# A graph network's front: VectorE's one-hots with the chunks innermost, and Q by halves of the nodes

### What is the reference?

```python
h = jnp.maximum(_layernorm(x, axis=-1), 0.0)
q = (h @ Wq + bq).reshape(N, H, HEAD)
k = (h @ Wk + bk).reshape(N, H, HEAD)
v = (h @ Wv + bv).reshape(N, H, HEAD)
scores = jnp.einsum('nhd,mhd->nhm', q, k) / np.sqrt(HEAD)
adj = jnp.zeros((N, N), jnp.float32).at[edge_index[0], edge_index[1]].set(1.0)
scores = jnp.where(adj[:, None, :] == 0, -1000000000.0, scores)
attn = jax.nn.softmax(scores, axis=1)
```

### Which lines change?

VectorE's destination one-hots get a tensor of their own, dst_own, in which a group's four chunks lie innermost (4 values of 2 bytes next to each other, 128 times). The compare then reads a prepared iota_own of the same layout, made by GpSimd, and the counting products read their weights from dst_own with a stride of 4 values. ScalarE's chunks stay contiguous, in a smaller one_dst. Each column tile of Q is made in two halves of 256 nodes: the first half of tile 0 stands ahead of the fourth transposes, those of tiles 1 to 3 right behind them, the second halves between the groups. The blank products between the transposes are 2, 2, 0 instead of 2, 4, 2 after tiles 1 to 3. The fourth tile is transposed into bank 4.

```diff
+    OWN = UN - ACT_CHUNKS
+    dst_own = place("dst_own", [P, RING // UN, P, OWN], F16, rVZ)
-    one_dst = place("one_dst", [P, RING, P], F16, rVZ)
+    one_dst = place("one_dst", [P, RING // UN * ACT_CHUNKS, P], F16, rVZ + RING // UN * OWN * P * 2)
+    iota_own = place("iota_own", [P, P, OWN], F16, rEP + 2 * MAT + 1024)
...
+        def first_bank(t):
+            return (4, 5, 6, 4)[t]
...
-            gp.wait_ge(consts, 4)
+            gp.iota(iota_own[:], pattern=[[1, P], [0, OWN]], base=0, channel_multiplier=0,
+                    allow_small_or_imprecise_dtypes=True).then_inc(consts, 1)
+            gp.wait_ge(consts, 5)
...
-                    slot = g * UN + (first % RING + UN - ACT_CHUNKS)
+                    slot = g * ACT_CHUNKS
...
-                    own = UN - ACT_CHUNKS
-                    chunks, slots = bass.ds(g * UN + first, own), bass.ds(g * UN + first % RING, own)
-                    nc.vector.tensor_tensor(one_dst[:, slots, :],
-                                            iota_n[:, 0:P].unsqueeze(1).to_broadcast([P, own, P]),
-                                            inner_dst[:, chunks].unsqueeze(2).to_broadcast([P, own, P]), ALU.is_equal)
+                    nc.vector.tensor_tensor(dst_own[:, bass.ds(g, 1)].squeeze(1), iota_own[:],
+                                            inner_dst[:, bass.ds(g * UN + first, OWN)].unsqueeze(1)
+                                            .to_broadcast([P, P, OWN]), ALU.is_equal)
...
-                    for s in range(g * UN % RING, g * UN % RING + UN):
-                        last = nc.tensor.matmul(ps[:, 7, 0:HALF], one_dst[:, s, :], one_src[:, s, :],
+                    turn = g % (RING // UN)
+                    for s in range(UN):
+                        dst = dst_own[:, turn, :, s] if s < OWN else one_dst[:, turn * ACT_CHUNKS + s - OWN, :]
+                        last = nc.tensor.matmul(ps[:, 7, 0:HALF], dst, one_src[:, turn * UN + s, :],
                                                 start=False, stop=False, skip_group_check=True)
...
-            for t, fill in enumerate((0, 2, 4, 2)):
+            def query_half(j, half):
+
+                n = slice(half * HN, (half + 1) * HN)
+                pe.wait_ge(T_made, 2 * (half + 1))
+                for k in range(DT):
+                    last = nc.tensor.matmul(ps[:, j, n], w_q[:, k, col(j)], T_sb[:, k, n], start=k == 0, stop=k == DT - 1)
+                if half:
+                    last.then_inc(q_done, 1)
+
+            for t, fill in enumerate((0, 2, 2, 0)):
+                if t == NT - 1:
+                    pe.wait_ge(raw_in["q"], 16)
+                    query_half(0, 0)
                 pe.wait_ge(ln_out, ln_out_no(LN0, t))
                 pe.wait_ge(consts, 4)
-                transposes(t, t)
+                transposes(first_bank(t), t)
                 blank(fill)
-            pe.wait_ge(T_made, NT)
-            pe.wait_ge(raw_in["q"], 16)
+            for j in range(1, PAIRS):
+                query_half(j, 0)
             groups = 0
             for j, ready in enumerate((1, 1, 2, 2)):
-                plain_columns_tile(j, j, w_q, q_done)
+                query_half(j, 1)
                 count_groups(groups, ready)
                 groups += ready
```

More of the change, by code:

```diff
@@ L606, in whole_T @@
                 act.wait_ge(tr_done, tr_no(T0, t))
-                nc.scalar.activation(T_sb[:, :, t * P:(t + 1) * P], ps[:, t, :].rearrange("p (k n) -> p k n", k=DT),
+                nc.scalar.activation(T_sb[:, :, t * P:(t + 1) * P],
+                                     ps[:, first_bank(t), :].rearrange("p (k n) -> p k n", k=DT),
                                      ACT.Copy).then_inc(T_made, 1)
@@ L827, in _ @@
             v.wait_ge(onehot_act, 1)
-            v.wait_ge(consts, 4)
+            v.wait_ge(consts, 5)
             def packed_one_hots(first, count):
```

### Where does the old version spend its time?

The page is one execution under the profiler, slowest core; times in us unless marked ns, Lnnn a source line. Parts: engine busy times, 40 slices in busy tenths (PEclk is TensorE's granted clock), DMA queues, the critical chain, the costliest instruction groups (busy, mean ns, idle before and its releaser), DMA issues.

```text
span 460.2 us, 5938 instructions
## 1 busy us (share of the span) xinstructions
PE 450.0 (98%) x2108; PEld 328.2 (71%) x2108; DVE 307.8 (67%) x559; ACT 190.8 (41%) x266; POOL 158.0 (34%) x107
## 2 busy tenths in 40 slices
PE   8999999999999999899999999999999999999997
PEld 3455544444469888678878888888888888888766
DVE  5999869999997998844857638143445327133865
ACT  5898735565034430441623262234303431227240
POOL 5000033442115682462244444244314444344100
PEclk9999999999999999899999999999999999999999
DMA  8780004900000853253020232123222232020002
GB/s 277 146 322 1 0 2 112 163 1 0 1 1 1 197 186 121 47 147 107 0 93 11 88 126 84 60 91 115 91 93 89 95 115 93 0 91 1 0 1 91
DMA packets 24202, 37.48 MB, mean 81 GB/s; under 512 B 5744, under 2 KB 6256, under 8 KB 24176
## 3 DMA queue, kind: packets, MB, share of 16 engines
q1 hardware_dynamic: 21728, 32.80, 21.3%
q0 software_dynamic: 2160, 4.19, 5.3%
q10 hardware_dynamic: 288, 0.13, 0.1%
HBM read 36.07 MB, written 1.05 MB: 81 GB/s over the span
## 4 chain that ended last, share of the span: by engine, by line
PE 81%; DVE 12%; ACT 2%; issue 2%; DVEq 1%; DMA 1%; POOL 0%
PE ps L1270 17%; PE ps L1272 17%; PE ps L1271 17%; PE ps L1343 4%; PE ps L1299 3%; PE ps L1298 3%; PE ps L1332 3%; DVE e_sb L399 2%; PE ps L1420 2%; PE ps L1325 2%; DVE rsum L957 1%; PE ps L1442 1%; DVE one_src L846 1%; DVE stats L772 1%; PE ps L1283 1%
## 5 line engine op out<-in xcount | busy, mean ns | idle before, releaser
L481 POOL TENSOR_TENSOR w_lo<-w_stage,w_hi 128x1024 fp32r<-128x1024 f32 x21 | 52.0, 2476 | 134.5 <-ACT w_hi L569 124.7
L569 ACT ACTIVATE w_hi<-w_stage 128x2048 fp32r<-128x2048 f32 x22 | 42.0, 1909 | 53.4 <-PE ps L1272 53.4
L482 POOL TENSOR_TENSOR w_lo<-w_stage,w_hi 128x1024 fp32r<-128x1024 f32 x21 | 54.8, 2608 | 0.0
L1270 PE MATMUL ps<-w_hi,hid_hi 128*128 128x512 f32 x112 | 43.6, 389 | 0.0
L1271 PE MATMUL ps<-w_lo,hid_hi 128*128 128x512 f32 x112 | 43.6, 389 | 0.0
L1272 PE MATMUL ps<-w_hi,hid_lo 128*128 128x512 f32 x112 | 43.6, 389 | 0.0
L1270 PE MATMUL ps<-T_hi,w_hi 128*128 128x512 f32 (+1 forms) x108 | 39.3, 364 | 0.0
L1272 PE MATMUL ps<-T_hi,w_lo 128*128 128x512 f32 (+1 forms) x108 | 38.6, 358 | 0.0
L1271 PE MATMUL ps<-T_lo,w_hi 128*128 128x512 f32 (+1 forms) x108 | 38.6, 357 | 0.0
L505 POOL TENSOR_TENSOR rstd<-vareps,scalars 128x1 f32<-128x1 f32 x24 | 16.3, 680 | 62.0 <-DVE vareps L774 62.0
L1170 DVE TENSOR_SCALAR tmp<-ps,bl 128x512 f32<-128x512 f32 x16 | 12.0, 749 | 38.2 <-ACT hid_hi L723 38.1
(11 more groups left out here) (236 smaller groups left out, 1036.4 us busy)
## 6 DMA issues: line engine op xcount, KB each, us to landing
w_stage<-in_L_gnn_Wr SPq DMA_DIRECT2D x8, 1024.0 KB, 5.1
w_stage<-in_L_gnn_Wl SPq DMA_DIRECT2D x8, 1024.0 KB, 5.3
w_stage<-in_L_gnn_W SPq DMA_DIRECT2D x5, 1024.0 KB, 5.7
x_sb<-in_x SPq DMA_DIRECT2D x4, 256.0 KB, 3.7
w_q<-in_L_gnn_Wq SPq DMA_DIRECT2D x1, 1024.0 KB, 8.0
w_k<-in_L_gnn_Wk SPq DMA_DIRECT2D x1, 1024.0 KB, 10.2
w_v<-in_L_gnn_Wv SPq DMA_DIRECT2D x1, 1024.0 KB, 5.9
w_o<-in_L_gnn_Wo SPq DMA_DIRECT2D x1, 1024.0 KB, 10.8
```

Source lines behind the costliest of these rows:

```text
L481: gp.tensor_tensor(w_lo[h][:, 0:2], stage[s][:, 0:2], f32(w_hi[h][:, 0:2]), ALU.subtract)
L482: gp.tensor_tensor(w_lo[h][:, 2:4], stage[s][:, 2:4], f32(w_hi[h][:, 2:4]), ALU.subtract)\
L569: nc.scalar.activation(w_hi[home(u)][:], stage[u % 2][:], ACT.Copy).then_inc(hi_made, 1)
L1270: nc.tensor.matmul(goal, a_hi, b_hi, start=start, stop=False, **kw)
```

### What were the times without the change?

| what | value |
|---|---|
| time, median of 3 runs | 461.87 us (461.79 to 461.9) |
| the profiled execution's own time | 462.0 us |
| its span | 460.2 us |
| PE busy | 450.0 us (98%) |
| PEld (weight loads) busy | 328.2 us (71%) |
| DVE busy | 307.8 us (67%) |
| ACT busy | 190.8 us (41%) |
| granted TensorE clock, mean | 0.996 |

### What happened to the run time?

About level: a run takes 0.19% less time than it did.

The changed kernel takes 461.18 us (median of 20 runs, 460.45 to 461.7), the kernel before 461.92 us (20 runs, 461.68 to 462.78): a ratio of 0.9981, 95% interval 0.9974 to 0.9987. That is 0.74 us less in medians. The changed kernel's runs differ more from each other: the middle half of them lies within 0.8 us, that of the kernel before within 0.2 us, with a few stragglers in both.

What follows compares the result with a forecast made beforehand. TensorE bounds the counting; ScalarE's ct_hi then ends last, at 55.9 instead of 56.55 us, though the counts come about 1.2 us earlier. That gains 0.6 us: 461.2 us predicted, range 459.9 to 462.6 us.

Steps and rivals of the forecast that it cites:

- The failed step: VectorE's one-hot compare (675 ns, 16 times): some tenths of a microsecond faster each, worth only the last group's 0.19 us wait.
- VectorE keep pace: Counting: VectorE keeps pace with a nearly gapless TensorE; the last group waited 0.19 us for it.
- The step that held: End of counting: ScalarE reaches ct_hi 1.0 us later, out of 1.62 us slack, at 55.9 us, and ends last.
- the forecast 1.4: ScalarE's one-hots: they start 1.4 us later, as ScalarE copies the fourth tile first.
- The term that was taken from one row: Front, start of Q: w_q lands at about 2.59 + 8.0 = 10.6 us; products of Q end 1.0 us earlier.
- winning back all of the 0.42 us: ScalarE's one-hots: the 0.42 us lost waiting for a free slot of the ring is no longer lost.
- The way to the slower side: TensorE's 64 one_dst loads, stride 8 bytes: if each 0.06 us slower than its hiding product, 464.5 us; slower by over 0.2%: 0.22.

### Why the prediction of 461.2 us was right, though one of its steps was not

**The main cause.** The gain of 0.74 us comes from two parts that pay in full only together. As Q is made by halves of the nodes, TensorE begins it before the fourth tile is transposed and copied, and VectorE's compare got cheap enough that the one-hots of the last group come early too. With the layout alone the kernel took 461.59 us (0.44 us less than 462.03), with the halves of Q alone 462.21 us (no gain), with both 461.18 against 461.92 us.

**The failed step: the cheaper compare was said to be worth only the 0.19 us for which the last group had waited.** That is the wait of the kernel before, where TensorE's products of Q ended later. With the halves but the old compare the same wait grew to 1.60 us and took the whole gain. VectorE's and TensorE's paths ended together, so each part's worth had to be taken with the other one in place: there the compare is worth the 0.74 us gained with both, and up to 0.9 us if the 0.18 us that the halves alone seemed to lose (462.21 less 462.03, within the noise) are counted. The prediction had VectorE keep pace and no term for its one-hots; with the change in place the last group still waits 0.69 us for them. In the profiled execution TensorE began K 1.9 us earlier (29.41 for 31.31 us), but the counts were there only 1.4 us earlier (VectorE read them at 52.97 instead of 54.35 us).

**What the compare saved and what arrived.** It fell from 675 to 424 ns, by 0.25 us in each of 16 groups. Over the first four groups VectorE came 1.0 us ahead (its fifth compare started at 20.27 instead of 21.29 us). Over the next eleven it took 29.07 us instead of 29.19 us: nearly nothing. The same first steps, 3.13, 2.77 and 2.76 us, stand in the kernel with the layout alone, where no slot of the ring was late. In the old layout one operand of the compare is repeated in the innermost dimension, in the new one both have adjacent values there. From the Trainium skill's page "VectorE: DVE Perf Modes", sections "What auto-detection actually checks" and "Side-by-side: where the cycles go for N=2048 bf16": the engine takes two elements per cycle when every tensor has 16 bits and a step of one. An estimate from the cycle counts of the second section, for 512 elements, is 698 ns in the slow mode and 431 ns in the fast one, and the trace comes within 4% of both (675 and 424 ns).

**The step that held: ScalarE ends last.** The prediction had ScalarE start its one-hots later behind the fourth transposes and reach ct_hi last. In the profiled execution w_q landed at 9.7 us, ScalarE started 0.7 us later instead of the forecast 1.4, and its chain ended about together with the digits, at 55.24 us: a gain of 1.31 us. In a kernel with the same order up to the fourth transposes (the first two groups counted earlier, 461.11 us), in whose profile w_q came 1.1 us later, ScalarE started at 13.8 us and began ct_hi at 56.24 us, 0.6 us behind the digits. For the typical run it is argued from the spread: with nothing waiting for w_q ahead of the fourth transposes, the middle half of the runs lay within 0.13 us, where that of the changed kernel's takes 0.8 us. With ScalarE's copy of w_hi moved behind ct_hi, which takes 1.9 us out of its chain, the median stayed (461.04 for 461.11 us), so the median doesn't show it.

**The term that was taken from one row: w_q lands 8.0 us after its issue.** In the eight profiles of this case it was 7.1 to 8.2 us, median 7.55 us. At one to one the median landing (0.45 us later than in after's profile) takes 0.45 us off the 1.31 us of the profiled execution and leaves about 0.9 us, near the 0.74 us measured. That sum is argued from two profiles (1.0 us later, ct_hi 1.0 us later); the landing of each timed run wasn't recorded. In the changed kernel a late w_q holds VectorE too, through the ring: its fifth compare starts 0.41 us behind the first group's products, as it does (0.42 us) where the profile shows it waiting for them. But with the first two groups counted earlier the median stayed (461.11 us), so the ring is not the only way.

**How near the number came is in part luck.** The forecast took w_q's landing 0.45 us later than the median of the profiles, which made the gain too small. It counted on ScalarE winning back all of the 0.42 us that it had waited for a slot of the ring, which made it too large: ScalarE started 0.70 us later and came to w_hi 0.44 us later (53.44 for 53.00 us), so it won back 0.26 us, and as much in the profile with the late w_q (1.70 and 1.44 us). And VectorE's one-hots, which had no term, happened to end no later than ScalarE.

**The way to the slower side didn't come.** The loads with a stride of 8 bytes take 113 ns where the contiguous ones take 98 ns. They stay behind the products: four products with such loads start 0.44 us ahead of the next four (18.98 to 19.42 us), as do four with contiguous loads (19.42 to 19.86 us). The Trainium skill's page "SBUF — State Buffer", section "Specifications (TRN2)", says that full bandwidth takes at least two accesses to a line of 16 bytes, which this stride just keeps to. By that the loads should take the same time; they measure 15 ns more, though the step between products doesn't show it.

**What is left in this order.** With the first half product moved behind the fourth transposes, and nothing else, the kernel took 461.68 us: all five half products ahead of the first group then ran later, and VectorE waited 1.02 us for the ring's first slot. With the first two groups counted earlier as well it took 460.77 us against 461.98 us. TensorE then began Q at 11.46 us: later than the 9.84 us of the change, earlier than the 12.23 us of before. What the change spent on the earliest start of TensorE was not needed once the ring's first slots came free in time.

### What carries over to other kernels?

Where two engines end together, the worth of a part is what it brings when the other part is in place: run each part alone, for 0.44 and 0 us can make 0.74 us together. A product moved ahead of a transfer's old slack ties all engines behind it to that transfer: look at how its landing varies between profiles, and expect the median landing, not that of one profiled execution. When products are moved ahead of the consumer of a ring, look at the ring's first reuse: 1.0 us lost at the fifth group stayed lost until the sixteenth.

### What did the runs show of the hardware?

- VectorE turned the shorter compare into time in the first four groups only. There the step from one compare to the next fell from 2.65 to 2.39 us; behind them the steps were 3.13, 2.77, 2.76, 2.63 and then 2.50 to 2.56 us (2.65 us before), with idle time that the profile calls issue (the engine waited for nothing that the profile shows) in the kernel with the layout alone:

```profile
20.23 0.42 DVE L845 TENSOR_TENSOR dst_own<-iota_own,inner_dst 128x512 f16 x1
20.58 2.37 DVE L853 TENSOR_SCALAR one_src<-iota_n,edge_m,edge_w 128x256 f16 x8
23.36 0.42 DVE L845 TENSOR_TENSOR dst_own<-iota_own,inner_dst 128x512 f16 x1 [0.41 <-issue]
23.71 2.13 DVE L853 TENSOR_SCALAR one_src<-iota_n,edge_m,edge_w 128x256 f16 x8
26.13 0.43 DVE L845 TENSOR_TENSOR dst_own<-iota_own,inner_dst 128x512 f16 x1 [0.29 <-issue]
```

  Why is not shown. Register operations of 93 ns stand among VectorE's instructions for one_src, in its sequencer, but no run changed them alone. In the changed kernel the profile puts the idle time before two of these compares down to TensorE; as the steps are the same with the slots long free, that name is not to be trusted.
- A compare with four adjacent values innermost and one operand repeated over the middle dimension ran as fast (424 ns) as a plain 16-bit operation of 512 elements in the same kernel (the maximum of s_max, 424 ns in the kernel before).
- A VectorE operation of 4 elements took 1.17 instead of 0.17 us beside GpSimd's subtraction: it ended at 62.73 us, the subtraction at 62.70 us. It was seen in one profile, and no run isolated it.
